# Rotated keys in a four-layer attention kernel: one VectorE addition and one transpose instead of two accumulating transposes

**Trace summary.** The page is one execution under the profiler, slowest core; times in us unless marked ns, Lnnn a source line. Parts: engine busy times, 40 slices in busy tenths (PEclk is TensorE's granted clock), DMA queues, the critical chain, the costliest instruction groups (busy, mean ns, idle before and its releaser), DMA issues.

```text
span 637.9 us, 21961 instructions
## 1 busy us (share of the span) xinstructions
PE 520.8 (82%) x9280; PEld 450.9 (71%) x9280; DVE 453.9 (71%) x1302; ACT 305.3 (48%) x507; POOL 253.1 (40%) x199
## 2 busy tenths in 40 slices
PE   6479988898789888978988788897777737999991
PEld 5367776777768766776777677676656637999991
DVE  3866867968877888797857978885889566334444
ACT  2344764276477425745743295367534304333330
POOL 5502901433263141613601451173161561777651
PEclk9859999869999997999989989899995757999997
DMA  5000006700000100000001000000000122123314
GB/s 149 2 2 1 4 3 226 270 3 4 18 2 4 36 2 3 3 19 2 2 4 36 4 1 20 2 2 3 3 2 3 36 84 52 57 79 124 114 35 148
DMA packets 17855, 24.87 MB, mean 39 GB/s; under 512 B 2880, under 2 KB 12480, under 8 KB 17696
## 3 DMA queue, kind: packets, MB, share of 16 engines
q1 hardware_dynamic: 15264, 18.30, 9.5%
q0 software_dynamic: 2496, 5.18, 2.4%
HBM read 17.24 MB, written 9.33 MB: 42 GB/s over the span
## 4 chain that ended last, share of the span: by engine, by line
PE 47%; DVE 28%; ACT 10%; issue 7%; POOL 6%; DMA 2%; SPq 0%; DVEq 0%; ACTq 0%; POOLq 0%
PE turn L704 8%; PE score L955 7%; PE small L967 7%; PE score L829 5%; PE small L866 5%; DVE stats L989 5%; PE score L776 4%; DVE rope L1110 3%; PE turn L721 3%; PE small L902 3%; POOL dispatched L566 2%; PE small L750 2%; DVE top L1139 2%; POOL rstd L519 2%; DVE prob L1141 2%
## 5 line engine op out<-in xcount | busy, mean ns | idle before, releaser
L519 POOL TENSOR_TENSOR rstd<-veps,mhalf 128x8 f32<-128x8 f32 x28 | 46.3, 1653 | 229.6 <-DVE veps L1032 211.3
L652 ACT ACTIVATE probT<-turn 128x512 f32<-128x512 f32 x96 | 52.6, 595 | 58.1 <-PE turn L704 58.0
L829 PE MATMUL score<-kE,qT 32*32 32x64 f32 (+1 forms) x3072 | 63.3, 257 | 14.4 <-issue 13.5
L829 PEld LDWEIGHTS score<-kE,qT 32*32 32x32 f32 (+1 forms) x3072 | 52.1, 121 | 24.7 <-issue 21.0
L1139 DVE TENSOR_REDUCE top<-score 128x16 f32<-128x1024 f32 (+1 forms) x48 | 58.4, 1218 | 15.4 <-PE score L829 15.3
L704 PE MATMUL turn<-ident,prob 128*128 128x128 f32 x384 | 56.5, 295 | 6.6 <-ACT probT L652 3.4
L1141 DVE TENSOR_TENSOR prob<-score,top 128x1024 f32<-128x1024 f32 x48 | 58.8, 1224 | 1.6
L646 ACT ACTIVATE prob<-prob 128x1024 f32<-128x1024 f32 x48 | 50.0, 1057 | 17.2 <-DVE prob L1141 16.9
L955 PE MATMUL score<-xT,w_now 128*128 128x128 f32 x368 | 51.5, 286 | 4.1 <-issue 2.9
L704 PEld LDWEIGHTS turn<-ident,prob 128*128 128x128 f32 x384 | 45.4, 150 | 13.2 <-issue 7.8
L575 POOL DMA_INDIRECT answers<-y_sb,home x46 | 44.8, 974 | 22.4 <-DVE y_sb L1274 13.2
(11 more groups left out here) (136 smaller groups left out, 1150.4 us busy)
## 6 DMA issues: line engine op xcount, KB each, us to landing
w_all<-in_w SPq DMA_DIRECT2D x2, 2048.0 KB, 20.8
dispatched<-in_slots_init SPq DMA_DIRECT2D x2, 1518.0 KB, 9.8
slots<-dispatched SPq DMA_DIRECT2D x6, 396.0 KB, 4.7
pairs<-answers SPq DMA_DIRECT2D x8, 256.0 KB, 3.5
ws<-in_w_s SPq DMA_DIRECT2D x4, 257.0 KB, 2.7
wt<-in_w_t SPq DMA_DIRECT2D x4, 257.0 KB, 2.7
vec<-in_vec_in SPq DMA_DIRECT2D x4, 256.0 KB, 3.8
out_x<-x_in SPq DMA_DIRECT2D x8, 128.0 KB, 1.9
```

The costliest lines, as they stand in the source:

```text
L519: nc.gpsimd.tensor_tensor(rstd[:, q.nth % 4, :], veps[:, q.nth % 4, :], mhalf[:, :], ALU.pow).then_inc(rstd_ready, 1)
L652: nc.scalar.activation(probT[:, q.nth % 2, 2 * k:2 * k + 2, 2 * h:2 * h + 2, :].rearrange("p k g n -> p k (g n)"), turn[:, u % 2, :].rearr ...
L829: last = nc.tensor.matmul(score[b * n:(b + 1) * n, g, c * 2 * n:(c + 1) * 2 * n], qT[q.half][rows, tok:tok + n], kE[q.half][rows, :, tok:t ...
```

**Timings so far.**

| | before |
|---|---|
| median of 3 runs | 643.79 us |
| lowest, highest | 639.79, 646.1 us |
| the profiled execution's own time | 639.7 us |
| span in the profile | 637.9 us |
| TensorE matmuls busy | 520.8 us (82%) |
| TensorE weight loads busy | 450.9 us (71%) |
| VectorE busy | 453.9 us (71%) |
| ScalarE busy | 305.3 us (48%) |
| GpSimd busy | 253.1 us (40%) |
| chain that ended last, TensorE and VectorE | 47% and 28% |
| mean granted TensorE clock | 0.918 |

**Computes.**

```
def _rotary(x):
    ...
    x1 = x[..., 0::2]
    x2 = x[..., 1::2]
    x_rot = jnp.stack((-x2, x1), axis=-1).reshape(x.shape)
    return x * cos + x_rot * sin

def _attention(x, w_qkv, w_out, b_out):
    ...
    q = _rotary(q)
    k = _rotary(k)
    scale = DIM_HEAD ** (-0.5)
    attn = jax.nn.softmax(jnp.einsum('bhid,bhjd->bhij', q, k) * scale, axis=-1)
    out = jnp.einsum('bhij,bhjd->bhid', attn, v)
    ...
```

**Patch.** VectorE adds the two key parts in place, in `rope1`, after it has made the shuffle and the product of the same tile's query, and counts the tile in a new semaphore. TensorE waits for that semaphore and makes four plain transposes of `rope1` for a tile, where it made eight, in pairs that accumulate.

```diff
+        key_sum = sem("key_sum")
...
-                        pe.wait_ge(rope_done, 2 * tile + 2)
+                        pe.wait_ge(key_sum, tile + 1)
                         for c in range(4):
                             cols = slice(c * P, (c + 1) * P)
-                            nc.tensor.matmul(turn[:, u % 2, cols], rope1[:, 2 * tile % 4, cols], ident[:, :], start=True,
-                                             stop=False, is_transpose=True)
-                            last = nc.tensor.matmul(turn[:, u % 2, cols], rope2[:, 2 * tile % 4, cols], ident[:, :], start=False,
-                                                    stop=True, is_transpose=True)
+                            last = nc.tensor.transpose(turn[:, u % 2, cols], rope1[:, 2 * tile % 4, cols], ident[:, :])
                         last.then_inc(turn_full, 1)
...
                         nc.vector.stream_shuffle(rope2[:, i % 4, :], score[:, i % 4, :], SWAP).then_inc(swapped, 1)
                         times(rope1, i, 0).then_inc(proj_free, 1)
+                        dve.wait_ge(rope_done, 2 * tile + 2)
+                        nc.vector.tensor_tensor(rope1[:, 2 * tile % 4, :], rope1[:, 2 * tile % 4, :], rope2[:, 2 * tile % 4, :],
+                                                ALU.add).then_inc(key_sum, 1)
```

**Effect.** Change in run time: +11.0%.

The changed kernel takes 712.46 us (median of 4 runs, 710.85 to 713.74) where the kernel before took 644.39 us beside it. The ratio is 1.110, with a 95% interval of 1.105 to 1.115: 68 us slower. A ratio here compares only executions that lie close to the fastest of their kernel, so it can differ from the quotient of two medians: beside the experiments the kernel before took 635.5 to 655.2 us. The profiled execution has a span of 711.4 us, and TensorE's mean granted clock is 0.846 in it, against 0.918 before.

The account below looks back on a forecast made before the run. The prediction took the order of work between VectorE and TensorE as the bound, not either engine alone. Its delays summed to 24 us, less 4 us for shorter folds: plus 20 us on 643.8, so 664 us, between 653 and 673.

Parts of the forecast that it names:

- the price of the addition: On VectorE, one 128x512 fp32 addition a key tile, priced at 682 ns from a sum of that shape: 22 us in all.
- The late keys: Project step near 180 us: keys ready 2.1 us later, the second tile's 2.8; its fold would start 2.7 us later.
- the 0.5 us that the prediction let each fold save there: Second tile's fold on TensorE, step near 180 us: with four transposes fewer it would take 0.5 us less.
- the next projection: Behind the fold of the step near 180 us: this projection, for which VectorE idles 3.10 us, comes 2.2 us later.
- the softmax behind two additions: After that projection VectorE has two more additions before the softmax, with no gap: 1.4 us more.
- the sum of the output: Step near 228 us: VectorE waits only 0.38 us there, so two additions push it by 1.0 us; 3 us in three layers.
- the last fold's scores: Fold near 256 us, on the chain: values and scores delayed by about 2.2 us, 6.6 us for three layers.
- The credit for TensorE: Folds that become shorter on TensorE's path elsewhere: 4 us taken off the predicted loss.

**Why the prediction was wrong: an addition of 0.68 us that took 1.44.**

The direction was right, and so was its reason: the addition stands on VectorE's and TensorE's common path. But 664 us were predicted, 653 to 673, and 712.5 were measured: 68 us of loss where 20 had been named. The step that failed is the price of the addition, and with it the assumption that TensorE keeps its speed.

**The main cause.** Each of the 32 additions reads two operands in SBUF, the on-chip working memory, and runs beside GpSimd, which works on the same tile's query. Only one of the two proceeds: the additions take 1438 ns on average, and those looked at end 0.55 us after GpSimd's instruction has ended, while GpSimd's own addition grows from 1277 to 1599 ns. With the addition moved ahead of the query, the same instruction takes 0.69 us when GpSimd rests and 1.5 us when it works. With GpSimd's product of the query and the sines left out of the changed kernel, so that VectorE is first, all 32 take 680 ns, and the kernel takes 682.9 us instead of 712.5; the same removal gains about 4 us in the kernel before. The addition put into the kernel before, without any engine waiting for it, makes it 6.8% slower, of the 11.0% of the whole change.

This is what the Trainium skill says in "SBUF — State Buffer", section "SBUF: two separate sides": a VectorE instruction with two SBUF inputs and a GpSimd instruction that reads SBUF take a shared pair of ports as an exclusive lock, not as a share of bandwidth. The rows here agree, in both directions (1438 against 680 ns on VectorE, 1599 against 1277 ns on GpSimd).

**The addition's price: the term that was mis-sized.** The prediction took 682 ns from an addition of the same shape. That one has one operand in PSUM and one in SBUF, so it said nothing of an instruction with both in SBUF beside GpSimd. 22 us of VectorE time were counted; 46.0 us came.

**The late keys.** The prediction had the second tile's fold 2.7 us later in the step at 180 us. It now starts 7.76 us behind the step's first key product (202.53 to 210.29) where it started 3.84 us behind it (180.62 to 184.46), so 3.9 us later. The step was right and its price too small: with the two additions at 1.44 us instead of 0.68 it would have said 4.2. The waits of TensorE for VectorE ahead of the folds are, in the kernel before and in the kernel after (total us, times, longest):

```profile
PE turn L791 <- DVE rope L1110: 4.6, 5, 1.0
```

```profile
PE turn L792 <- DVE rope L1130: 41.1, 17, 3.1
```

**TensorE's clock: a term that was missing.** The sum took every TensorE duration as it stood. Ahead of the two folds of that step TensorE now rests for 2.57 and 2.65 us. Within the first of these waits the granted clock went from 1.00 (2.4 GHz) to 0.50 (1.2 GHz), where it had stayed at 1.00 through the same step before. The fold's four transposes then took 1.09 us, as long as eight had taken, so that the 0.5 us that the prediction let each fold save there did not come; 128 small matmuls took 2.71 us instead of 1.92 on the chain, 32 score matmuls 1.98 instead of 1.10. Filling the waits ahead of 16 folds with idle matmuls brought that step back to 1.00, its four transposes to 0.66 us and its small matmuls to 1.99, and the kernel to 701.1 us, so something like 11 us are the clock's behind these waits alone. The Trainium skill's page "TensorE: Matmul & The Clock Gate", Part 1, ties the level to how busy TensorE has been; that agrees with the fall in these waits.

**The sum, step by step.** In one round of the four project steps the prediction let the next projection come 2.2 us later, the softmax behind two additions another 1.4, the sum of the output 1.0 and the last fold's scores 2.2 us: 6.8 us. In the two traces the same distances, counted from the start of each project step, grew by 4.7 us (8.03 to 12.75), 7.0 (39.36 to 46.32, up to the next project step), 2.3 (5.32 to 7.58) and 5.0 (8.56 to 13.57, up to the first softmax instruction), and the part between the third and the fourth, for which nothing was counted, by 1.6: 20.5 us. All four places were the right ones, and each was counted at less than half. In the second distance two additions of 1.44 us explain 2.9 of the 7.0; in the rest TensorE's matmuls run longer, at 0.89 of the clock instead of 1.00. How much of it is the clock alone was not isolated: with the filler ahead of the earlier folds it stays at 45.81 us and 0.93.

**The credit for TensorE.** 4 us were taken off for shorter folds. The kernel before with half of its fold's transposes left out, and nothing else changed, took 652.9 us, ratio 1.020 (1.005 to 1.035): no gain. In its trace the stretch at 180 us is 9.20 us long instead of 8.03, at a clock of 0.81 instead of 1.00. That the shorter fold itself lowered the clock, by the longer rest that it leaves, fits this, but the reading of the stretch rests on one trace.

**What adds up.** The parts overlap and can't be summed. The addition by its mere presence costs 6.8 per cent (5.3 to 8.2); the remaining 4.2 points, 29 us between medians, come when the fold waits for it. The time in which additions are held is worth about 25 us, and the clock behind the filled waits about 11. With every addition at the 0.68 us of the prediction the kernel still took 682.9 us, 19 us above the 664 predicted, so the price was the largest error but not the only one; how the rest divides into waiting and clock stays open.

**What to carry to other kernels.**

Before work moves to VectorE, look at where both operands lie and at what GpSimd does in that moment: take the price from a row with the same memories and the same neighbour, not only the same shape. A TensorE saving can be worth nothing where the engine only rests instead, as with the halved fold here; look at what the granted clock does behind each new wait. An instruction put behind others in an engine's list delays all that waits for it by the sum of them, so put it where its result is wanted, and where GpSimd rests.

**What the runs showed of the hardware.**

- A 128x512 fp32 addition of two SBUF operands on VectorE took 0.67 to 0.69 us with no GpSimd instruction ahead of it, and 1.39 to 1.49 us beside GpSimd's work on the query; under a longer GpSimd addition it took up to 2.11 us. In the places looked at it ended 0.55 us after the GpSimd instruction that it had met.
- VectorE's products that read PSUM beside the same GpSimd instructions kept their 0.67 to 0.68 us.
- TensorE's granted clock went from 1.00 to 0.50 within a wait of 2.57 us, and four 128x128 fp32 transposes took 1.09 us behind it, against 0.66 us with idle matmuls in the wait.
- With half of the transposes of each fold left out the kernel took 650.3 to 655.7 us, beside 635.5 to 655.2 us for the whole folds: no gain, with a mean granted clock of 0.884 to 0.902 against 0.899 to 0.929.
